# Statistics loads on 128 partitions, forty opening products and spread coefficient sets in an attention and convolution kernel

## The edit

- The first statistics are loaded as 24 transfers of 1 MB on 128 partitions (before: 32 of 768 KB on 96), from a new copy of the input in units of 8 rows. Load i goes to set i % 3, so that in one set each partition holds one channel; VectorE has 96 statistics instructions and three aggregates, and 6 small products bring the partitions' moments to channels and groups.
- They are taken from block 10 on, one load every 3.5 blocks (before: from block 8, every 3.15). EARLY is 94 (111) and V_FIRST 105 (122).
- Nine coefficient sets no longer stand ahead of block 0. All 13 come one per two blocks, after blocks 4, 6, ... 28. Ahead of block 0 stand 40 products of 480 columns whose result nothing reads; they start when the first row of x has its moving copy.
- The internal array of v is laid out by units of 8 rows, and ScalarE makes the high part of each opening row directly behind its moving copy.

```diff
--- before.py
+++ after.py
 TAIL_AT = 2
-STATS_FROM = 8
-STATS_STEP = 3.15
-EARLY = 111
-V_FIRST = 122
-COEFS_FIRST = 9
+STATS_FROM = 10
+STATS_STEP = 3.5
+EARLY = 94
+V_FIRST = 105
+STATS_LOADS = C * NU // 128
+STATS_SETS = 3
+COEFS_FROM = 4
+COEFS_STEP = 2
+WARM = 40
...
 def coefs_after(block):
-    return [COEFS_FIRST + block] if COEFS_FIRST + block < NL else []
+    return [d for d in range(NL) if COEFS_FROM + d * COEFS_STEP == block]


 def stats_after(block):
-    return [i for i in range(NU) if STATS_FROM + int(i * STATS_STEP) == block]
+    return [i for i in range(STATS_LOADS) if STATS_FROM + int(i * STATS_STEP) == block]


...
         v_sum = [t[0:C, :] for t in v_sum_room]
-        st_x = xv + v_sum
+        st_x = [xv_room[:, 0, :], xv_room[:, 1, :]] + v_sum_room
...
             pool.wait_ge(raw_loaded[(FIRST_ROWS - 1) % RAW_RING], ((FIRST_ROWS - 1) // RAW_RING + 1) * 16)
-            for i in range(NU):
+            stats_rows = x_units.rearrange("u c n -> (u c) n")
+            for i in range(STATS_LOADS):
                 if i >= 4:
                     pool.wait_ge(stats_taken, (i - 3) * UP)
-                pool.dma_start(st_x[i % 4][:, :],
-                               x[0, :, i * U:(i + 1) * U, :].rearrange("c h w -> c (h w)")).then_inc(
-                                   stats_loaded[i % 4], 16)
+                pool.dma_start(st_x[i % 4][:, :], stats_rows[i * 128:(i + 1) * 128, :]).then_inc(stats_loaded[i % 4], 16)
...
                     pool.wait_ge(v_made, (u - 1) * UP)
-                pool.dma_start(xv[u % 2][:, :],
-                               x[0, :, u * U:(u + 1) * U, :].rearrange("c h w -> c (h w)")).then_inc(
-                                   xv_loaded[u % 2], 16)
+                pool.dma_start(xv[u % 2][:, :], x_units[u]).then_inc(xv_loaded[u % 2], 16)
...
-                rows = v_dram[:, u * UB:(u + 1) * UB, :].rearrange("c j n -> c (j n)")
+                rows = v_dram[u].rearrange("c j n -> c (j n)")
...
             small = bank(V_BANK)
-            for d in range(COEFS_FIRST):
-                lag_coefs(d)
+            pe.wait_ge(xm_written, 1)
+            for _ in range(WARM):
+                nc.tensor.matmul(bank(T_BANK)[0:C, 0:LAGN], xm[:, 0, 0, :], xm[:, 0:5, 0, :], start=True, stop=True)
             for blk in range(BLOCKS):
                 lag_products(blk // PHASES, blk % PHASES)
                 for d in coefs_after(blk):
@@ -796,7 +810,12 @@
                     pe.wait_ge(ident_loaded, 16)
                     pe.wait_ge(setup_taken, NL)
                     dve("squares0")
-                    step(nc.tensor.matmul(small[0:C, 0:2], const_("avg_sum", C), st0[:, :], start=True, stop=True))
+                    for first, table in ((4, STATS_SETS), (0, 0)):
+                        for k in range(STATS_SETS):
+                            ins = nc.tensor.matmul(small[0:C, first:first + 2],
+                                                   stats_const[:, (table + k) * C:(table + k + 1) * C],
+                                                   moments[:, k, :], start=(k == 0), stop=(k == STATS_SETS - 1))
+                    step(ins)
...
             for row in range(HALO, FIRST_ROWS):
-                for d in range(3 * (row - HALO), 3 * (row - HALO) + 3):
-                    keep_coefs(d)
                 low_half(row)
...
                 for i in stats_after(blk):
                     dve.wait_ge(stats_loaded[i % 4], (i // 4 + 1) * 16)
                     for q in range(UP):
-                        nc.vector.bn_stats(stats[:, i * UP + q, :], st_x[i % 4][:, q * 512:(q + 1) * 512]).then_inc(
+                        nc.vector.bn_stats(stats[:, i % STATS_SETS, i // STATS_SETS * UP + q, :], st_x[i % 4][:, q * 512:(q + 1) * 512]).then_inc(
                             stats_taken, 1)
                 if blk == EARLY:
                     stats_done(dve)
-                    step(nc.vector.bn_aggr(moments[:, 0:2], stats[:, :, :].rearrange("c n s -> c (n s)")))
+                    for k in range(STATS_SETS):
+                        step(nc.vector.bn_aggr(moments[:, k, :], stats[:, k, :, :].rearrange("c n s -> c (n s)")))
                     after("moments0")
-                    step(nc.vector.scalar_tensor_tensor(moments[:, 2:3], moments[:, 0:1], moments[:, 0:1],
-                                                        moments[:, 1:2], ALU.mult, ALU.add))
-                    step(nc.vector.tensor_scalar(st0[:, 0:1], moments[:, 0:1], float(H * W), None, ALU.mult))
+                    step(nc.vector.tensor_tensor(mean_sq[:, :], moments[:, :, 0], moments[:, :, 0], ALU.mult))
                     after("mean_sq0")
-                    step(nc.vector.tensor_scalar(st0[:, 1:2], moments[:, 2:3], float(H * W), None, ALU.mult))
+                    step(nc.vector.tensor_tensor(moments[:, :, 1], moments[:, :, 1], mean_sq[:, :], ALU.add))
+                    pe("means0")
+                    step(nc.vector.tensor_copy(st0[:, :], bank(V_BANK)[0:C, 4:6]))
                     group_scale(gm0, bank(V_BANK)[0:C, 0:2], "0")
...
             for row in range(FIRST_ROWS - 1):
                 moving_half(row)
-                if row < FIRST_ROWS - 2:
-                    high_half(row)
+                high_half(row)
             tail(HALO)
             moving_half(FIRST_ROWS - 1)
-            high_half(FIRST_ROWS - 2)
             tail(HALO + 1)
             high_half(FIRST_ROWS - 1)
             for blk in range(BLOCKS):
@@ -1677,7 +1693,9 @@
```

More of the change, by code:

```diff
@@ L243 @@
 for _name, _n in (("ident", 128), ("avg_sum", C), ("off_head", C),
-                  ("counts", NL), ("ones", 128), ("near", MC), ("direct", len(DIRECT) * C), ("mirror", len(MIRROR) * C)):
+                  ("counts", NL), ("ones", 128), ("near", MC), ("direct", len(DIRECT) * C), ("mirror", len(MIRROR) * C),
+                  ("group_means", STATS_SETS * C), ("channel_sums", STATS_SETS * C)):
     CONSTS[_name] = (_at, _at + _n)
@@ L248 @@
 LATE_CONST = CONSTS["direct"][0]
+STATS_CONST = CONSTS["group_means"][0]
 def constants():
@@ L261, in constants @@
     p = np.arange(128)
+    for k in range(STATS_SETS):
+        held_by = (32 * k + p) % C
+        part("group_means")[:, k * C:(k + 1) * C] = (held_by[:, None] // CPG == c[None] // CPG) / (4 * CPG)
+        part("channel_sums")[:, k * C:(k + 1) * C] = (held_by[:, None] == c[None]) * (H * W / 4)
     part("avg_sum")[:C] = (c[:, None] // CPG == c[None] // CPG) / (CPG * H * W)
@@ L296 @@
                "taps_turned", "bias_row", "spread"])
-DVE_STEPS = (["moments0", "mean_sq0", "sums0", "squares0", "mean0", "meansq0", "var0", "vareps0", "rstd0", "fold_diag0",
+DVE_STEPS = (["moments0a", "moments0b", "moments0", "mean_sq0", "squares0", "sums0", "mean0", "meansq0", "var0", "vareps0", "rstd0", "fold_diag0",
               "fold0", "folded_qk", "ring_taps", "row_sums", "col_sums", "out_rows2", "out_rows1", "out_cols2", "out_cols1", "corner_rows2",
@@ L316, in at, with build @@
     return steps.index(name) + 1
-def build(nc, x, x_tiles, x_first, x_blocks, x_bottom, x_edge, x_cols, qkv_wT, dw_t, lag_t, dw_rep, dw_v, proj_wT, w1T, bn, w2T, b2, bias,
+def build(nc, x, x_units, x_tiles, x_first, x_blocks, x_bottom, x_edge, x_cols, qkv_wT, dw_t, lag_t, dw_rep, dw_v, proj_wT, w1T, bn, w2T, b2, bias,
           const, select, out, out_edges):
@@ L327, in build @@
     coef_dram = nc.dram_tensor("coef", [C, NL, 2 * QK], f32, kind="Internal").ap()
-    v_dram = nc.dram_tensor("v", [C, H // 2 + 1, 2 * W], f32, kind="Internal").ap()
+    v_dram = nc.dram_tensor("v", [NU, C, UB, 2 * W], f32, kind="Internal").ap()
+    v_bottom_dram = nc.dram_tensor("v_bottom_rows", [C, 2 * W], f32, kind="Internal").ap()
     with ExitStack() as ctx:
@@ L346, in build @@
         taps = sb("taps", [C + TAPS, 3 * C])[C:C + TAPS, :]
-        moments = sb("moments", [C, 4])
+        moments = sb("moments", [128, STATS_SETS, 2])
+        mean_sq = sb("mean_sq", [128, STATS_SETS])
         st0 = sb("st0", [C, 2])
@@ L360, in build @@
         edge_cols = sb("edge_cols", [K1, 4, H + 2])
-        ring_w = sb("ring_w", [K1, TAPS, 3 * C])
-        lags = sb("lags", [K1, NL, K1])
+        ring_room = sb("ring_w", [128, TAPS, 3 * C])
+        ring_w = ring_room[0:K1, :, :]
+        stats_const = ring_room[:, :, :].rearrange("p t a -> p (t a)")[:, 0:2 * STATS_SETS * C]
+        lags_room = sb("lags", [128, NL, K1])
+        lags = lags_room[0:K1, :, :]
         coef_v = sb("coef_v", [C, NL, C])
-        stats = lags[:, :, :].rearrange("p d c -> p (d c)")[0:C, 0:NU * UP * 6].rearrange("p (n s) -> p n s", s=6)
+        stats = lags_room[:, :, :].rearrange("p d c -> p (d c)")[:, 0:STATS_LOADS * UP * 6].rearrange(
+            "p (k n s) -> p k n s", k=STATS_SETS, s=6)
         row4, col4 = sb("row4", [C, 4]), sb("col4", [C, 4])
@@ L377, in build @@
         v_stage = ExitStack()
-        xv_room = sb("v_x", [C + TAPS, 2, U * W], stack=v_stage)
+        xv_room = sb("v_x", [128, 2, U * W], stack=v_stage)
```

(32 more changed lines are left out.)

## The computation

```python
# x: (8, 96, 256, 256) float32; GroupNorm has 32 groups of 3 channels
x = x + attention(gn(x))        # layer 0
x = x + dynamic_conv(gn(x))     # layer 1
...
def _L0_conv_ref(x, qkv_w, qkv_dw_w, proj_w):
    qkv = _conv(x, qkv_w, 'VALID')                       # 1x1, 96 -> 288
    qkv = _conv(qkv, qkv_dw_w, 'SAME', groups=3 * C)     # 3x3 depthwise
    q, k, v = jnp.split(qkv, 3, axis=1)
    ...
    attn = jnp.einsum('bhcn,bhdn->bhcd', q, k) * scale   # q, k of unit norm; channels x channels, 6 heads
    attn = jax.nn.softmax(attn, axis=-1)
    out = jnp.einsum('bhcd,bhdn->bhcn', attn, v).reshape(B, C, H, W)
    return _conv(out, proj_w, 'VALID')
...
def _L1_conv_ref(x, w1, gamma, beta, running_mean, running_var, w2, b2, bias):
    weight = _dynamic_weight(x, w1, gamma, beta, running_mean, running_var, w2, b2)   # from the pooled x
    return _per_sample_depthwise(x, weight, bias)                                     # 3x3
```

## Where the time went without the edit

| | |
|---|---|
| time, median of 3 runs | 1197.09 us (1195.99 to 1197.37) |
| time of the profiled execution | 1197.51 us |
| its span, slowest core | 1195.7 us (cores 1191.2 to 1195.7) |
| PE busy | 1176.0 us, 98% |
| DVE busy | 977.6 us, 82% |
| ACT busy | 584.4 us, 49% |
| L769, the products | 3072, 750.6 us |
| L785, rows of v | 131.6 us |
| L1173, statistics, 128 instructions | 673 ns each |
| DMA | 225.57 MB, mean 189 GB/s |

### Its profile

The page is one execution under the profiler, slowest core; times in us unless marked ns, Lnnn a source line. Parts: engine busy times, 40 slices in busy tenths (PEclk is TensorE's granted clock), DMA queues, the critical chain, the costliest instruction groups (busy, mean ns, idle before and its releaser), DMA issues.

```text
span 1195.7 us, 16038 instructions; the slowest of 8 cores (1191.2 to 1195.7 us)
## 1 busy us (share of the span) xinstructions
PE 1176.0 (98%) x6388; PEld 988.7 (83%) x6388; DVE 977.6 (82%) x1152; ACT 584.4 (49%) x982; POOL 134.3 (11%) x245
## 2 busy tenths in 40 slices
PE   7999999999999999999999999999999999999998
PEld 6888888777777777777777777777799999999998
DVE  3477755699999999999899999998875786777887
ACT  4133333666575756575656666553120444333455
POOL 2011102001010101010101011010200111111100
PEclk9999999999999999999999999999998999999999
DMA  9889975375767566665757575556949888988624
GB/s 238 242 236 253 245 197 154 98 180 147 202 141 192 133 188 157 179 164 155 183 152 171 160 184 141 143 114 141 286 136 247 246 244 249 269 257 248 198 115 162
DMA packets 44170, 225.57 MB, mean 189 GB/s; under 512 B 6940, under 2 KB 8197, under 8 KB 28054
## 3 DMA queue, kind: packets, MB, share of 16 engines
q0 software_dynamic: 20704, 119.95, 39.5%
q1 hardware_dynamic: 23130, 101.53, 30.0%
q10 hardware_dynamic: 262, 3.07, 0.9%
HBM read 147.10 MB, written 77.41 MB: 188 GB/s over the span
## 4 chain that ended last, share of the span: by engine, by line
PE 87%; DVE 9%; ACT 2%; issue 1%; DMA 1%; ACTq 0%; DVEq 0%
PE banks L769 47%; PE banks L1034 15%; PE banks L969 10%; PE banks L785 8%; DVE v_sum_a L1093 4%; DVE v_sum_b L1093 3%; PE banks L754 1%; PE banks L842 1%; DVE x_turned L1079 1%; PE banks L890 1%; PE banks L861 1%; PE banks L821 1%; ACT x_turned L1425 1%; DMA v_x<-in_lag_t 1%; ACT v_last_tap L1491 0%
## 5 line engine op out<-in xcount | busy, mean ns | idle before, releaser
L769 PE MATMUL banks<-x_moving,x_turned 128*128 128x480 f32 x3072 | 750.6, 399 | 0.0
L769 PEld LDWEIGHTS banks<-x_moving,x_turned 128*128 128x128 f32 x3072 | 580.6, 189 | 152.0 <-issue 66.0
L1093 DVE SCALAR_TENSOR_TENSOR v_sum_b<-v_rows_b,v_dw,v_sum_b 96x1024 f32<-96x1024 f32 (+1 forms) x161 | 271.5, 1710 | 14.4 <-ACT v_sum_b L1487 11.8
L1093 DVE SCALAR_TENSOR_TENSOR v_sum_a<-v_rows_a,v_dw,v_sum_a 96x1024 f32<-96x1024 f32 (+2 forms) x168 | 272.9, 1647 | 10.5 <-ACT v_sum_a L1487 7.3
L1607 ACT ACTIVATE y<-banks,bias_all 128x128 f32<-128x128 f32 x384 | 110.0, 370 | 162.4 <-PE banks L1034 160.0
L1425 ACT ACTIVATE x_moving<-x_turned_raw 128x768 fp32r<-128x768 f32 x110 | 87.7, 835 | 117.7 <-PE banks L769 111.6
L1355 DVE TENSOR_TENSOR bands<-constants,spread 128x264 f32<-128x264 f32 x384 | 140.7, 425 | 0.7 <-PE banks L1034 0.2
L785 PE MATMUL banks<-v_x,w_fold 96*96 96x512 f32 x256 | 131.6, 594 | 2.4 <-ACT v_rows_a L1465 2.3
L1079 DVE TENSOR_TENSOR x_turned<-x_turned_raw,x_turned 128x1152 fp32r<-128x1152 f32 x64 | 86.4, 1350 | 54.6 <-ACT x_turned L1425 54.5
L969 PE MATMUL banks<-out_w,v_in 97*128 97x128 f32 x1016 | 124.4, 282 | 0.6 <-DVE x_even L1312 0.6
L969 PEld LDWEIGHTS banks<-out_w,v_in 97*128 97x128 f32 x1016 | 121.0, 199 | 0.8 <-issue 0.7
(11 more groups left out here) (227 smaller groups left out, 661.6 us busy)
## 6 DMA issues: line engine op xcount, KB each, us to landing
x_turned_raw<-in_x_tiles SPq DMA_DIRECT2D x64, 576.0 KB, 6.8
v_x<-in_x POOLq DMA_DIRECT2D x48, 768.0 KB, 11.0
v_in<-v SPq DMA_DIRECT2D x32, 768.0 KB, 8.0
v<-v_last_tap POOLq DMA_DIRECT2D x31, 768.0 KB, 11.8
x_in<-in_x_blocks SPq DMA_DIRECT2D x24, 768.0 KB, 10.6
out<-y POOLq DMA_DIRECT2D x72, 256.0 KB, 7.1
v<-v_sum_a POOLq DMA_DIRECT2D x16, 768.0 KB, 7.7
v<-v_sum_b POOLq DMA_DIRECT2D x16, 768.0 KB, 8.0
```

The costliest lines, as they stand in the source:

```text
L769: ins = nc.tensor.matmul(bank(k)[:, 0:LAGN], xt[:, slot, start:start + 128], xm[:, p, first:first + 5, :].rearrange("p s c -> p (s c)"), s ...
L1093: return nc.vector.scalar_tensor_tensor(made, rows, v_dw[:, t:t + 1], made, ALU.mult, ALU.add)
```

## Timing with the edit

New time over old: 0.9972, so close to no change.

The changed kernel takes 1194.26 us (median of 10 runs); the kernel before, run beside it, 1197.43 us (10 runs). The ratio is 0.9972, 95% interval 0.9962 to 0.9983: 0.28% faster, some 3.4 us, where 9 us were forecast. The profiled execution took 1194.42 us. A few executions in which one die ran slower are left out of the ratios.

The account below looks back on a forecast made before the run. TensorE was taken as the bound until block 512 is done, so work ahead of and between its products counts. Opening 8.7 less statistics 0.5 plus v stage 0.9 gave about 9 us: 1188.0 us, range 1184.5 to 1193.0.

Parts of the forecast that it names:

- The direction: Whole kernel: faster than before, chance 0.86; within 0.2% 0.06, slower 0.08.
- the opening as the source of the gain: Opening to block 29: the equivalent start of TensorE's products moves from 37.4 to 28.7 us, 8.7 us sooner.
- the price of a set: Coefficient sets between fast products: each costs half of before, estimated 0.85 us, 11.1 us for thirteen.
- the sign of the v stage: Stage making rows of v, 17 blocks earlier: VectorE's taps get 3.16 instead of 3.03 blocks per pair, gaining 0.9 us.
- Products and sets of before behave like a start at 37.4 us: Opening before: 24 + 80 products done at 60.04 us are worth 22.7 us at 218 ns each.
- The 40 products run some 12 times at 403 ns, then at 218, to 17.6 us: Ahead of block 0: products start after the first moving copy at 6.71 us and take 10.9 us.
- The statistics products add 0.5 us: Statistics: the six added products cost TensorE about 0.5 us.
- The strongest way to the other side: Opening: sets between blocks keep products slow until block 29, ending near 114 us, not 75; about 1236 us; slower given 0.08.
- The sum: Whole kernel: 8.7 us opening less 0.5 statistics plus 0.9 v stage, about 9 us gained.

## Afterwards

### Why the prediction was wrong

The direction held, and so did the opening as the source of the gain; the price of a set and the sign of the v stage did not. The time, 1194.26 us instead of 1188.0, lies above the range of 1184.5 to 1193.0.

**Main cause of what was measured.** The kernel is faster because of its opening. Dense products now come first, so that those of the blocks take 218 ns from the start (before, the first 36, up to 45 us, took 403 to 450 ns each with what the sets beside them cost them, 7.8 us more in all), and the 13 coefficient sets, spread between them, take 15.2 us (13 x 1.17) instead of 21.8 (9 x 1.60 and 4 x 1.84). Against these 14.4 us, 16.6 us of waiting and opening products stand ahead of the first block where 7.6 us of waiting stood ahead of the first set. When 29 blocks and the 13 sets are done, 5.5 us are left. With the old opening put back alone the kernel took 1203.76 us, 0.54% more than before; 5.6 us went to a longer wait of the first set for the lag taps (the 131.6 KB that it reads), and even without that nothing was gained. The statistics products (+0.8 us), the stage that makes the rows of v, moved forward (+1.4), and slightly wider spaced products (+0.2) then gave 2.4 us back.

**Step by step.**

- *Products and sets of before behave like a start at 37.4 us, with everything behind it at 218 ns.* Right: 174 products end at 75.3 us, 37.9 of it fast products.
- *The 40 products run some 12 times at 403 ns, then at 218, to 17.6 us.* Right: one gap of 512 ns and twelve of 400, then 220 ns, 11.4 us to block 0. They started at 5.2 instead of 6.7 us, as the first row landed sooner, so block 0 came at 16.6. The fifth moving copy, which block 0 needs, ended at 15.57 us, so the 40 products held it for 1.0 us at most. Without them block 0 started at 16.3 us, the copy being later in that execution, and the products ended 1.1 us later.
- *A set between fast products costs half, 0.85 us, 11.1 us for 13.* **This is the step that failed most.** A set costs 1.17 us, 15.2 for 13: 4.1 us too little, of which the earlier block 0 returned 1.0. Half of the 1.60 us that a set takes behind another set is 0.80, which is right for its columns. The term that was mis-sized is the border, the time lost where TensorE goes from products to a set and back. The prediction read the 4.54 us of a block and its set, in the kernel before, as six products of 450 ns and a set of 1.84 us, so as a border of 0.24 us. But the products there start 400 ns apart, as behind the sets; only the first product is followed after 567 ns and the last, by the set, after 531. So 0.30 us more belong to the border, which makes it 0.54 us. Between fast products it is still 0.37 us, and the forecast of 0.85 left 0.05 for it. By the starts in the trace the set's first product comes 0.31 us after the product ahead of it, where 0.22 is usual, and its first product, its last and the product behind it are each followed 0.08 to 0.11 us late: 0.37 us in all, 1.17 with the columns. With the sets two at a time each pair was 0.35 us cheaper and the kernel took 1190.45 us, so the border is what costs. That the weight loads make it is argued from a gap in them (below), and not isolated.
- *The statistics products add 0.5 us.* 0.8: twelve instructions take 0.94 us where two took 0.09.
- *Wider spacing of the rows of v gives VectorE's taps more room and gives back part of the 2.3 us that TensorE waits there.* **Failed, with the sign wrong.** TensorE waits there for ScalarE and not for VectorE's taps. ScalarE has begun a unit (8 rows of v) and has a row of x with the double copy to do before it keeps the next row of v; that is a matter of phase, and happened three times before and five times after. It cost 1.4 us. With the statistics and the stage at their old times, and all else as changed, there were three waits again and those 1.4 us were gone (1192.11 us); shifted by one block with a step of 3.14 instead of 3.16 blocks, one wait was left and the kernel took 1188.78 us. The sum had 0.9 us of gain there: 2.3 us off.
- *The strongest way to the other side: sets between the blocks keep the products slow for 29 blocks.* It did not happen, nor without the 40 products.

The border before the change is read from its chain of waits (start us, us, what): a set behind a set takes 1.28 + 0.32 = 1.60 us, a set behind products 1.52 + 0.32 = 1.84, and the six products between two sets 2.70, where six of 400 ns are 2.40.

```profile
20.67 1.28 PE banks L754 x4
21.95 0.32 PE banks L756 x2
...
24.97 1.52 PE banks L754 x4
26.49 0.32 PE banks L756 x2
26.81 2.70 PE banks L769 x6
```

Together: 3.2 (sets less the earlier start) + 2.3 (v stage) + 0.3 (statistics) + 0.2 (spacing) = 6.0 us, the distance between the 9 forecast on the span and the 3.1 measured there.

The Trainium skill, "TensorE: Matmul & The Clock Gate", section "Back-to-back issue gap", says that in a stream of weight loads and matmuls the spacing is set by both operations. The trace does not bear out that the load sets it here: a product's weight load of 128 columns takes 187 ns and the spacing is 218 ns, and the opening products, whose loads of 96 columns take 160 ns, are 220 ns apart. That page of the Trainium skill has a formula for a lone matmul, columns over 2.4 plus 2.5 ns; for 480 columns that is 202.5 ns, an estimate from the page, and the measured 218 ns decides. Its cold form, columns over 1.2, gives 400 ns, an estimate likewise, and that is the spacing of the opening products from the second to the fourteenth.

The Trainium skill, "TensorE: Matmul & The Clock Gate", section "Part 2: What happens when you issue a matmul", says that TensorE pulls weight loads ahead of matmuls in flight, while these stay in order. Between the products the trace agrees: the load that begins at 26.49 us is that of the product that starts at 26.70, and runs while the product of 26.48 us does. At the border to a set it shows a gap in the loads instead. The timeline of the changed kernel at 27 us, PEld and PE:

```profile
26.49 0.19 PEld L782 LDWEIGHTS banks<-x_moving,x_turned 128*128 128x128 f32 x1
27.01 0.56 PEld L767 LDWEIGHTS banks<-coef_first,taps 9*96 9x96 f32 x4 [0.34 <-issue]
```

The load of the set's first weights does not begin until 0.34 us after the last one ended. Why it isn't pulled ahead there no run tells.

### What to carry to other kernels

A short piece of work put between dense products costs its own columns plus a border, here 0.37 us between products of 218 ns and 0.54 us between products of 400 ns. To price it, take a row in which it already stands between such products, subtract the products at the spacing that they have among themselves, and count all that is left as the piece: a mean over the products beside it hides part of the border. Put several pieces together if the buffers allow. A small share of busy time does not free an engine from the path: when two programs of one engine meet in the same few blocks, its order makes the bound engine wait, and the number of such meetings depends on the phase of two step sizes, which can be counted before it is tried. Before a gain is booked to looser spacing, look at what each of the waits was for.

### What the runs showed that was not expected

- The listed clock does not show the slow opening: the stretch from 5.22 to 10.53 us is listed at 1.00, and yet its products lie 400 ns apart, the spacing of 480 columns at 1.2 GHz, those from 10.87 us on 220 ns. The trace's own clock records begin only at 10.8 us (in the kernel before at 44.7 us), which is where the products become fast; ahead of that the 1.00 is no reading. Windows of the changed kernel over the 40 products' line (PE busy, PEld busy, PEclk, DMA share, GB/s):

```profile
5.22:10.53 5.31, 5.31 (x13) 3.72 (x14) 1.00 0.92 262
10.53:16.57 6.04, 6.04 (x28) 4.28 (x26) 1.00 1.00 289
```

- The transfer of the lag taps, 131.6 KB, landed 5.6 us later with its destination in pieces (144 packets in its queue instead of 36) and the old opening put back; that the pieces are the cause was not isolated. In the changed kernel nothing waits for it; where the sets open the kernel it cost more than the whole gain.
- With the phase changed by one block and the step by 0.02 blocks the kernel took 1188.78 us, the fastest of all, 0.65% below before. Nothing in that edit changes how much work there is.
